# Normed z of second groups on GpSimd, and gate and up products that begin with the high part, in a gated attention and expert kernel

## What was changed

`z_norm` of the second group of each pair leaves ScalarE's list and enters GpSimd's, ahead of the norm of x for the pair to come; that of the first group stays on ScalarE. The semaphore of normed z becomes two, one for each engine. The gate and up products wait at first only for xf_hi. In the first chunk of the shared expert, the four products with xf_hi, of gate and of up, come first, and the two with xf_lo follow; the second chunk keeps its order. In the second stage, the xf_lo product moves from second to third place, and its wait stands right before it for the first tile of a pair.

```diff
@@ GpSimd
+            def z_norm(g):
+                at, q = GROUP * (g % ROW_RING), g // 2
+                pool.wait_ge(s_zb, g + 1)
+                if g >= ROW_RING:
+                    pool.wait_ge(sent[g % ROW_RING], 16 * GROUP * (g // ROW_RING))
+                for j in range(GROUP):
+                    last = pool.tensor_scalar(rows[:, at + j, 0:H], x1[:, g % X1_RING, j, :], root[:, q % 2, PT + j:PT + j + 1],
+                                              z_bias[:, 1, j:j + 1], ALU.mult, ALU.add)
+                last.then_inc(s_z[1], 1)
...
+                if pair_live(routed):
+                    z_norm(2 * routed + 1)
                 if pair_live(c):
                     if c > 0:
                         x_norm(2 * c)
...
-            for g in range(GROUPS - 6, GROUPS):
+            for g in range(GROUPS - 6, GROUPS - 4):
+                scatter(g)
+            z_norm(GROUPS - 1)
+            for g in range(GROUPS - 4, GROUPS):
                 scatter(g)
@@ ScalarE, copy_xf
-                act.activation(xf_hi[:, h, :], zd_bank(g)[:, :], ACT.Identity, bias=lnb[:, :], scale=lnw[:, :])
+                act.activation(xf_hi[:, h, :], zd_bank(g)[:, :], ACT.Identity, bias=lnb[:, :], scale=lnw[:, :]).then_inc(s_xf_hi, 1)
@@ ScalarE, the loop and its end
-                if pair_live(routed):
-                    z_norm(2 * routed + 1)
                 copy_probs(b)
...
-            z_norm(2 * final + 1)
             shared_silu(2 * final, 0, PAIRS)
@@ TensorE, z_transposes and shared_gate_up
-                pe.wait_ge(s_z, g + 1)
+                pe.wait_ge(s_z[h], g // 2 + 1)
...
-                pe.wait_ge(s_xf_lo, g + 1)
+                pe.wait_ge(s_xf_hi, g + 1)
...
-                for bank, at, signal in ((gate_bank, m * P, s_gate), (up_bank, I + m * P, s_gus)):
-                    for i, (xf, w) in enumerate(((xf_hi, gate_up_lo), (xf_hi, gate_up_hi), (xf_lo, gate_up_hi))):
-                        last = pe.matmul(bank[:, :], w[:, E, at:at + P], xf[:, h, :], start=(i == 0), stop=(i == 2))
-                    last.then_inc(signal, 1)
+                if m == 0:
+
+                    for bank, at in ((gate_bank, 0), (up_bank, I)):
+                        pe.matmul(bank[:, :], gate_up_lo[:, E, at:at + P], xf_hi[:, h, :], start=True, stop=False)
+                        pe.matmul(bank[:, :], gate_up_hi[:, E, at:at + P], xf_hi[:, h, :], start=False, stop=False)
+                    pe.wait_ge(s_xf_lo, g + 1)
+                    for bank, at, signal in ((gate_bank, 0, s_gate), (up_bank, I, s_gus)):
+                        pe.matmul(bank[:, :], gate_up_hi[:, E, at:at + P], xf_lo[:, h, :], start=False, stop=True).then_inc(signal, 1)
+                else:
...
@@ TensorE, gate_and_up of the second stage
-                pe.wait_ge(t_xf_lo, n + 1)
+                pe.wait_ge(t_xf_hi, n + 1)
...
-                    for k, (xf, w) in enumerate(((xf_hi, gate_up_lo), (xf_lo, gate_up_hi), (xf_hi, gate_up_hi))):
+                    for k, (xf, w) in enumerate(((xf_hi, gate_up_lo), (xf_hi, gate_up_hi), (xf_lo, gate_up_hi))):
+                        if i == 0 and k == 2:
+                            pe.wait_ge(t_xf_lo, n + 1)
```

More of the change, by code:

```diff
@@ L200, in flamingo_kernel @@
         s_zroot02, s_zerr, s_zroot, s_zb, s_bs = sem("s_zroot02"), sem("s_zerr"), sem("s_zroot"), sem("s_zb"), sem("s_bs")
-        s_z, s_zT_ps, s_xfT, s_xf_lo, s_lg = sem("s_z"), sem("s_zT_ps"), sem("s_xfT"), sem("s_xf_lo"), sem("s_lg")
+        s_z = [sem("s_z_first"), sem("s_z_second")]
+        s_zT_ps, s_xfT, s_xf_lo, s_lg = sem("s_zT_ps"), sem("s_xfT"), sem("s_xf_lo"), sem("s_lg")
+        s_xf_hi, t_xf_hi = sem("s_xf_hi"), sem("t_xf_hi")
         s_gate, s_gus, s_as, s_hs, s_dn = sem("s_gate"), sem("s_gus"), sem("s_as"), sem("s_hs"), sem("s_dn")
@@ L551, in z_norm @@
             def z_norm(g):
-                at, h = GROUP * (g % ROW_RING), g % 2
-                z_scale = z_root if h == 0 else root[:, g // 2 % 2, PT:PT + GROUP]
+                at = GROUP * (g % ROW_RING)
                 act.wait_ge(s_zb, g + 1)
@@ L558, in z_norm @@
                     last = act.activation(rows[:, at + j, 0:H], x1[:, g % X1_RING, j, :], ACT.Identity,
-                                          bias=z_bias[:, h, j:j + 1], scale=z_scale[:, j:j + 1])
-                last.then_inc(s_z, 1)
+                                          bias=z_bias[:, 0, j:j + 1], scale=z_root[:, j:j + 1])
+                last.then_inc(s_z[0], 1)
             def final_residual_and_z(g):
@@ L663, in affine @@
                 cols = slice(0, P * tiles_of(n))
-                act.activation(xf_hi[:, h, cols], b_zT2[:, cols], ACT.Identity, bias=lnb[:, :], scale=lnw[:, :])
+                act.activation(xf_hi[:, h, cols], b_zT2[:, cols], ACT.Identity, bias=lnb[:, :],
+                               scale=lnw[:, :]).then_inc(t_xf_hi, 1)
                 act.activation(xfT[:, h, cols], b_zT2[:, cols], ACT.Identity, bias=lnb[:, :],
@@ L724, in root_refined @@
                 if c >= 4:
-                    dve.wait_ge(s_z, 2 * (c - 4) + 2)
+                    dve.wait_ge(s_z[1], c - 3)
                 dve.scalar_tensor_tensor(root[:, c % 2, cols], root_err[:, cols], 1.5, root0[:, cols], ALU.add, ALU.mult).then_inc(s_root, 1)
@@ L749, in residual @@
                 if g >= X1_RING:
-                    dve.wait_ge(s_z, g - X1_RING + 1)
+                    dve.wait_ge(s_z[h], (g - X1_RING) // 2 + 1)
                     dve.wait_ge(s_base0, g - X1_RING + 1)
@@ L788, in z_root_refined @@
                 if q >= 1:
-                    dve.wait_ge(s_z, 2 * q - 1)
+                    dve.wait_ge(s_z[0], q)
                 dve.scalar_tensor_tensor(z_root[:, :], z_err[:, :], 1.5, z_root0[:, :], ALU.add, ALU.mult).then_inc(s_zroot, 1)
@@ L798, in z_scalars @@
                     if g >= 2:
-                        dve.wait_ge(s_z, g - 1)
+                        dve.wait_ge(s_z[1], q)
                 z_scale = z_root if h == 0 else root[:, q % 2, PT:PT + GROUP]
@@ L1239, in shared_gate_up @@
                 gate_bank, up_bank = chunk_banks(g, m, attn)
-                for bank, at, signal in ((gate_bank, m * P, s_gate), (up_bank, I + m * P, s_gus)):
-                    for i, (xf, w) in enumerate(((xf_hi, gate_up_lo), (xf_hi, gate_up_hi), (xf_lo, gate_up_hi))):
-                        last = pe.matmul(bank[:, :], w[:, E, at:at + P], xf[:, h, :], start=(i == 0), stop=(i == 2))
-                    last.then_inc(signal, 1)
+                if m == 0:
[6 more added lines that the diff above has]
+                else:
+                    for bank, at, signal in ((gate_bank, P, s_gate), (up_bank, I + P, s_gus)):
+                        pe.matmul(bank[:, :], gate_up_lo[:, E, at:at + P], xf_hi[:, h, :], start=True, stop=False)
+                        pe.matmul(bank[:, :], gate_up_hi[:, E, at:at + P], xf_hi[:, h, :], start=False, stop=False)
+                        pe.matmul(bank[:, :], gate_up_hi[:, E, at:at + P], xf_lo[:, h, :], start=False, stop=True).then_inc(signal, 1)
             def logits(g):
```

## The computation

```python
x = x + tanh(g_xattn) * xattn(_layernorm(x), ctx, ctx, W_out, b_out)   # 64 batches of 128 tokens, H = 128, 120 keys
x = x + tanh(g_ffn) * ffn(_layernorm(x), ...)
# ffn(z), z = _layernorm(x):
xf = layernorm(z) * ln_w + ln_b
logits = xf @ router_w                                # 8 experts
top_idx, top_score = argmax(logits), sigmoid(max(logits))
xe = xf * top_score                                   # only for the chosen expert e
routed = (silu(xe @ gate[e]) * (xe @ up[e])) @ down[e]   # inner size 256
shared = silu(xf @ sh_gate) * (xf @ sh_up) @ sh_down
return z + routed + shared
```

## The kernel as it stood

| | before |
|---|---|
| median of 3 runs | 336.81 us (336.62 to 338.1) |
| profiled execution, its own time | 332.75 us |
| span of that execution | 331.0 us |
| PE busy | 284.1 us (86%) |
| DVE busy | 241.9 us (73%) |
| ACT busy | 227.8 us (69%) |
| POOL busy | 192.7 us (58%) |

### Profiler output for the unedited kernel

The page is one execution under the profiler, slowest core; times in us unless marked ns, Lnnn a source line. Parts: engine busy times, 40 slices in busy tenths (PEclk is TensorE's granted clock), DMA queues, the critical chain, the costliest instruction groups (busy, mean ns, idle before and its releaser), DMA issues. The chain is left out here.

```text
span 331.0 us, 7726 instructions
## 1 busy us (share of the span) xinstructions
PE 284.1 (86%) x1999; PEld 250.3 (76%) x1999; DVE 241.9 (73%) x873; ACT 227.8 (69%) x548; POOL 192.7 (58%) x288
## 2 busy tenths in 40 slices
PE   0787797989988989979889869899999999979970
PEld 0576587978978978869779758787788988868860
DVE  3519569689698798796767985889777877757850
ACT  3377798787986996987988777656566666646610
POOL 3242142286585683883883736747677775576773
PEclk9999999999999999999999999999999999999997
DMA  7997022044052063021020216754545444254310
GB/s 147 255 334 185 4 62 64 0 116 138 3 152 101 2 188 95 1 88 43 34 82 18 104 50 198 206 189 130 139 128 141 136 130 132 76 145 132 96 43 6
DMA packets 37449, 35.52 MB, mean 107 GB/s; under 512 B 4870, under 2 KB 33801, under 8 KB 37408
## 3 DMA queue, kind: packets, MB, share of 16 engines
q1 hardware_dynamic: 31776, 22.38, 26.3%
q0 software_dynamic: 5344, 12.66, 10.9%
q10 hardware_dynamic: 288, 0.00, 0.0%
HBM read 21.18 MB, written 14.30 MB: 107 GB/s over the span
## 5 line engine op out<-in xcount | busy, mean ns | idle before, releaser
L442 POOL DMA_INDIRECT out<-gate_up,srow x71 | 73.4, 1033 | 35.4 <-issue 32.1
L403 POOL DMA_INDIRECT sorted_rows<-rows,pos x64 | 63.5, 992 | 24.6 <-issue 18.0
L380 POOL TENSOR_SCALAR n<-x_sb,root,x_bias 128x128 f32<-128x128 f32 x60 | 26.3, 452 | 55.6 <-DVE x_bias L730 55.6
L664 ACT ACTIVATE xf_hi<-bank,lnb,lnw 128x256 fp32r<-128x256 f32 (+1 forms) x36 | 20.3, 563 | 41.6 <-PE bank L1356 41.5
L1406 PE MATMUL bank<-down,probsT 128*128 x284 | 38.2, 277 | 1.4 <-DVE gate_up L1129 1.4
L676 ACT ACTIVATE act_s<-bank,srow 128x256 f32<-128x256 f32 x71 | 33.6, 474 | 5.1 <-PE bank L1379 4.6
L1406 PEld LDWEIGHTS bank<-down,probsT 128*128 128x128 f32 x284 | 34.6, 192 | 2.8 <-issue 2.8
L1242 PE MATMUL bank<-xf_hi,gate_up_lo 128*128 128x512 f32 x64 | 28.0, 437 | 9.5 <-DVE hid_s L828 7.5
L1113 DVE SCALAR_TENSOR_TENSOR n1T<-bank,srow,act_s 128x256 f32<-128x256 f32 x71 | 33.8, 483 | 2.8 <-ACT act_s L676 2.4
L391 POOL TENSOR_SCALAR rows<-x,base_scale,base_bias 128x128 f32<-128x128 f32 x56 | 25.0, 458 | 16.9 <-DVE base_bias L812 16.7
L1379 PE MATMUL bank<-gate_up_lo,xf_hi 128*128 x71 | 31.2, 440 | 1.8 <-DVE xf_lo L1104 0.9
(11 more groups left out here) (145 smaller groups left out, 697.5 us busy)
## 6 DMA issues: line engine op xcount, KB each, us to landing
srow<-sorted_rows SPq DMA_DIRECT2D x71, 129.0 KB, 2.1
x_sb<-in_x SPq DMA_DIRECT2D x16, 256.0 KB, 3.7
ctx_sb<-in_ctx SPq DMA_DIRECT2D x16, 240.0 KB, 4.4
sorted_rows<-filling SPq DMA_DIRECT2D x9, 129.0 KB
out<-gate_up,srow POOLq DMA_INDIRECT x71, 2.4
gate_up<-in_L_ffn_gate_w SPq DMA_DIRECT2D x1, 1024.0 KB, 7.6
gate_up<-in_L_ffn_up_w SPq DMA_DIRECT2D x1, 1024.0 KB, 10.1
sorted_rows<-rows,pos POOLq DMA_INDIRECT x64, 2.9
```

What stands on the lines that cost most here:

```text
L380: last = pool.tensor_scalar(n1[:, h, j, :], x_sb[:, g % X_RING, j, :], root[:, q % 2, t:t + 1], x_bias[:, q % 2, t:t + 1], ALU.mult, ALU.add)
L403: pool.indirect_dma_start(out=scratch, out_offset=bass.IndirectOffsetOnAxis(ap=pos[:, p % 2, t:t + 1], axis=0), in_=rows[:, GROUP * slot + ...
L442: pool.indirect_dma_start(out=out_rows, out_offset=bass.IndirectOffsetOnAxis(ap=srow_i[:, slot, i, TOKEN:TOKEN + 1], axis=0), in_=res[:, n ...
```

## Expected

TensorE was taken to set most of each pair's period of about 23 us. Six pairs gaining 0.22 us each give 1.3 us, with perhaps 0.3 us at the edges: 335.2 us predicted, range 333.8 to 337.0.

## On the chip

Change in run time: +0.94%.

The changed kernel took 340.24 us (median of 20 executions, 335.65 to 345.68), and the kernel before, run beside it, 336.44 us. The ratio is 1.0094 with a 95% interval of 1.0057 to 1.0132: 0.9% slower, where a small gain was forecast. The profiled execution took 335.93 us, against 332.75 us before.

The account below looks back on a forecast made before the run.

Parts of the forecast that it names:

- 0.40 us of waiting: Second group's z transposes on TensorE stood 0.40 us for ScalarE's norm; GpSimd starting it earlier removes that.
- 0.22 us per pair: xf_lo on VectorE and the roots of the next z, held by z_sq, gain about 0.22 us per pair.
- 1.6 us: Whole kernel: six pairs gain 0.22 us each, 1.3 us, and perhaps 0.3 us at the edges.
- only lets TensorE come to that wait sooner: Gate products beginning with the high part: TensorE only comes sooner to the next first group's 0.94 us wait; no gain counted.
- The way to a slower kernel that the forecast named: GpSimd's norm of x 1.7 us later; transposes and copy waiting 0.5 us lose 3.5 us, giving 338.7 us; slower: chance 0.12.
- The two orders of the second stage: Routed stage: TensorE runs without gaps, so its reordered products remove nothing.

## Review

### Why the prediction was wrong

The main cause of the outcome: TensorE came sooner to a wait that itself hardly moved, the one for ScalarE's normed z of the next pair's first group. It stood idle there for 1.53 us instead of 0.94 us, and after that its granted clock fell from 2.4 to 1.2 GHz for a while. Over an execution the granted share of full speed was 0.951 against 0.979 before. Filling the idle stretch with five useless products brought it back to 0.979 and the time from 340.24 to 335.87 us; in ratios to the kernel before, from 1.0094 to 0.9978.

- The move of the norm was read rightly. The forecast had 0.40 us of waiting vanish and 0.22 us per pair arrive. The norm of the next first group came 0.27 us earlier, counted from the attention products of the pair: it started 5.44 us after them (116.70 less 111.26) instead of 5.71 us (118.15 less 112.44). With the norm moved and the order left alone the kernel took 335.57 us, a ratio of 0.9969 (0.9934 to 1.0003), so about 1 us less and just inside the noise; 1.6 us had been forecast for the whole change.
- The step that failed is the sentence that beginning the gate products with the high part "only lets TensorE come to that wait sooner". It was priced at nothing, as time that would be waited for anyway. With the order alone changed the wait grew from 0.94 to 1.28 us, the clock went to 0.9585 and the time to 338.66 us, a ratio of 1.0078. Earlier work in front of a fixed wait is not free when the idle pieces run together: with the norm moved and the old order, TensorE waits 0.45 us for xf_lo and then 0.84 us for the norm; with the order alone changed it waits about as long there, but in one piece of 1.28 us, and the kernel takes 3.1 us more. With both changes it is 1.53 us in one piece.
- What a fall costs depends on what stands behind it. In the changed kernel one pair with a fall of 3.4 us took 23.35 us, where the kernel before took 23.02 us, since work at half speed fills the 0.77 us that TensorE before waited for VectorE's product of gate and up (`hid_s`) a little later. The fall that lasted twice as long had no more such waits to fill: its pair took 25.06 us, against 22.92 us with the idle stretch filled. The products after that wait, before and then in the changed kernel:

```profile
78.58 0.47 PE L1242 MATMUL bank<-xf_hi,gate_up_lo 128*128 128x512 f32 x1 [0.77 <-DVE hid_s L828]
```

```profile
77.04 0.48 PE L1258 MATMUL bank<-xf_hi,gate_up_lo 128*128 128x512 f32 x1
```

- The way to a slower kernel that the forecast named, GpSimd's later norm of x holding up transposes, did not happen: GpSimd still stood idle for 3.10 us ahead of the moved norm, and the transposes of normed x show no wait. The loss it named, 3.5 us before other gains, is near the measured 3.8 us only by chance.
- The two orders of the second stage take about the same time, as forecast. The second stage's first transposes start at 205.09 us of 331.0 before and at 208.01 us of 334.2 after: 125.9 and 126.2 us to the end. 2.92 of the 3.2 us between the spans arose ahead of it.

The first transposes of the second stage, before and then in the changed kernel:

```profile
205.09 0.41 PE L1356 MATMUL bank<-ident,srow 128*128 128x128 f32 x2
```

```profile
208.01 0.41 PE L1380 MATMUL bank<-ident,srow 128*128 128x128 f32 x2
```

Left open: why the last fall, at 188.9 us, came after a stretch of logit products of 8 columns with no idle piece above 0.25 us, in a place where the profiled execution of the kernel before, with 0.55 us of idle time, kept its clock. It does not hang on the longer wait: the kernel with that stretch filled, the one with the norm alone moved and the one with nothing but a longer wait show a fall in the same place, at 186.8, 188.6 and 190.6 us. And of a wait of a given length, no run shows which execution pays for it.

### What to carry to other kernels

When a change lets TensorE do its work earlier but not the event behind its next wait, add up the idle pieces that come together ahead of that event, and look at the granted clock after it; two short waits can be cheaper than one of the same sum. If the clock falls there, leaving the work where it was, or putting work into the stretch, can be worth more than the start gained; here useless work did it, and useful work was not tried. And compare the granted clock of all executions, not of the profiled one alone, since a profiled execution can miss the falls that most others have.

### What the runs showed of the hardware

- In the profiled executions of the changed kernel and of the one with the order alone, the clock fell after ten of twelve idle stretches of 1.24 to 1.59 us that were followed by short work, and not at once but 1.0 to 2.2 us after their end. It fell after none of six of 1.41 to 1.44 us in the kernel with one more copy on ScalarE, so the length alone does not decide. The Trainium skill (TensorE: Matmul & The Clock Gate, A second HAM failure mode: psum-queue depth-cycling) describes small idle pieces between groups of products that make the clock swing between its two levels; the changed kernel's trace agrees, with a clock of 0.93 to 0.85 over 23 us at about 21.5 us of busy TensorE.
- The changed program had clocks between 0.926 and 0.962 in its 20 executions, and the time went with it: 335.65 us at 0.962, 340.46 us at 0.943 and 345.68 us at 0.926.
- Useless work on TensorE, 6 times five products that show 1.33 us together, shortened the changed kernel by some 3.9 us (ratios to the kernel before of 0.9978 and 1.0094).
- GpSimd's residual of a second group took 2.28 us instead of 1.73 us when it ran later, beside VectorE's xf_lo and statistics. It lay in GpSimd's slack and cost nothing: the kernel with the norm alone, where GpSimd's work is the same, took 335.57 us.
